# A four-layer graph network: second layer's projection and maxima rearranged, masks of the third attention shared between two engines

**Trace summary.** One profiled execution on the slowest core, in us unless ns is written; L12 is line 12 of the kernel. 1 busy time (PEld: TensorE's weight loads), 2 busy tenths in 40 slices (PEclk: granted clock), 3 DMA queues, 4 the chain that ended last, 5 costly groups with the idle time before them and its releaser, 6 DMA issues. The chain is left out here.

```text
span 1839.3 us, 19896 instructions
## 1 busy us (share of the span) xinstructions
PE 1503.7 (82%) x6700; PEld 609.1 (33%) x6700; DVE 1436.8 (78%) x1659; ACT 1219.5 (66%) x1424; POOL 212.8 (12%) x112
## 2 busy tenths in 40 slices
PE   6998877786687887588888888884996779999996
PEld 4664423332232222322222222232542233433333
DVE  5325469999839999799999999967676878788874
ACT  6665666764459999299999999983117934444432
POOL 0000058777300000000000000002002100000000
PEclk9999989999979999699999999995998989999998
DMA  9104522222222221244544555431446445565541
GB/s 345 48 1 188 203 65 68 66 70 70 80 86 77 92 92 46 95 149 172 172 157 161 172 170 169 148 116 49 184 161 225 163 126 172 160 173 171 169 129 46
DMA packets 84668, 239.24 MB, mean 130 GB/s; under 512 B 10627, under 2 KB 16910, under 8 KB 80718
## 3 DMA queue, kind: packets, MB, share of 16 engines
q1 hardware_dynamic: 84566, 237.96, 38.7%
HBM read 201.03 MB, written 36.90 MB: 129 GB/s over the span
## 5 line engine op out<-in xcount | busy, mean ns | idle before, releaser
L2412 ACT ACTIVATE l_U<-l_ps,l_e 128x1024 f32<-128x1024 f32 x96 | 106.8, 1112 | 141.2 <-PE l_ps L2315 141.2
L2326 PE MATMUL l_acc<-l_W,l_hW 128*128 128x512 f32 x384 | 187.4, 611 | 12.1 <-DVE l_W L2461 5.7
L1519 ACT ACTIVATE l_ps<-l_X,l_ad,l_per_head 128x1024 f32<-128x1024 f32 x160 | 192.4, 1203 | 4.9 <-DVE l_X L1555 4.9
L1308 ACT ACTIVATE l_t<-l_masked,l_ad 128x1024 bf16<-128x1024 f32 x180 | 180.9, 1257 | 0.0
L1530 ACT ACTIVATE l_E<-l_ps 128x1024 f32<-128x1024 f32 x160 | 163.2, 1020 | 14.5 <-PE l_ps L1474 13.3
L979 DVE TENSOR_TENSOR_SCAN l_hs<-l_dA,l_state,l_dBu 128x512 f32<-128x512 f32 x128 | 156.8, 1266 | 16.3 <-POOL l_dBu L719 7.4
L2461 DVE TENSOR_TENSOR l_W<-l_U,adjT 128x1024 f32<-128x1024 f32 x96 | 117.4, 1223 | 52.9 <-ACT l_U L2412 52.5
L719 POOL TENSOR_TENSOR l_dBu<-adjT,l_bc 128x1024 f32<-128x1024 f32 x64 | 150.3, 2354 | 54.6 <-DVE l_hs L979 39.8
L1485 PE MATMUL l_acc<-l_E,l_V 128*32 128x512 f32 x1024 | 136.4, 604 | 23.1 <-DVE l_sums L1569 9.9
L1474 PE MATMUL l_ps<-l_BT,ident_b 128*128 128x512 bf16 x512 | 153.7, 382 | 0.0
L1471 PE MATMUL l_ps<-l_rows,ident_b 128*128 128x512 bf16 x320 | 97.8, 387 | 48.1 <-ACT l_ps L1519 37.0
(11 more groups left out here) (375 smaller groups left out, 2654.9 us busy)
## 6 DMA issues: line engine op xcount, KB each, us to landing
l_BT<-adj_masks SPq DMA_DIRECT2D x128, 512.0 KB, 3.3
l_mk<-l_masks SPq DMA_DIRECT2D x96, 512.0 KB, 3.6
adjT<-in_adjT SPq DMA_DIRECT2D x16, 1024.0 KB, 5.6
l_bc<-l_b_rows SPq DMA_DIRECT2D x64, 256.0 KB, 3.1
l_masks<-l_mk SPq DMA_DIRECT2D x32, 512.0 KB, 3.7
adj_bf<-l_adj_b SPq DMA_DIRECT2D x32, 256.0 KB, 2.0
adj_masks<-l_mask SPq DMA_DIRECT2D x16, 512.0 KB, 2.9
l_BT<-l_masks SPq DMA_DIRECT2D x16, 512.0 KB, 4.1
```

Source lines behind the costliest of these rows:

```text
L1308: act.activation(out, masked[:, h % 2, half, :, :].rearrange("p q c -> p (q c)"), ACT.Identity, bias=ad[:, jb, h:h + 1]).then_inc(s_t, 1)
L1519: act.activation(ps[:, g % PR, :, :].rearrange("p q c -> p (q c)"), X[:, g % XR, :], ACT.Prelu, bias=ad[:, jb, h:h + 1], scale=of_heads["e ...
L2326: mm = pe.matmul(acc[:, q, :], hW[:, jb, :], W[:, g % 2, ds(q * CH, CH)], start=jb == 0, stop=jb == NB - 1, skip_group_check=True)
```

**Old kernel.**

| What | Value |
|---|---|
| profiled execution | 1841.11 us, span 1839.3 us |
| mean granted clock of TensorE over the span | 0.952 |
| TensorE, VectorE, ScalarE busy | 82%, 78%, 66% |
| start of the second layer's normalisation | 501.6 us |
| 550 to 610 us (maxima): ScalarE busy | all of it |
| 740 to 760 us: granted clock | 0.66, then 0.54 |
| 1500 to 1740 us (third attention): TensorE busy, clock | 57.0, 58.8, 58.0, 58.5 us of each 60; 1.00 |
| the same: VectorE busy | 47.9, 49.7, 51.0, 47.5 us of each 60 |
| third attention, steps in 1495 to 1770 us | 89, so 3.09 us each |
| pass over two bfloat16 tiles, 128x2048 (L1333) | 1218 ns |
| dBu on GpSimd, 128x1024 (L719) | 2354 ns |
| loads of a mask pair in the third attention, issue to landing | 3.6 us |

**Reference program.**

```python
h = jnp.maximum(_layernorm(x, axis=-1), 0.0); x = x + L1(h, adj)
# L1: relu(adj @ x @ gcn_w + gcn_b), norm, then a Mamba scan:
#   hst = exp(dt * A) * hst + dt * B * u ;  y = hst @ C
h = jnp.maximum(_layernorm(x, axis=-1), 0.0); x = x + L2(h, adj)
# L2, 8 heads of 16:
h = (x @ W.T).reshape(n, H, D)
a_src = jnp.einsum('nhd,hd->nh', h, attn_src)
a_dst = jnp.einsum('nhd,hd->nh', h, attn_dst)
attn = a_src[:, None, :] + a_dst[None, :, :]
attn = attn + adj_matrix[:, :, None] * edge_W[:, 0] + edge_b
mask = (adj_matrix > 0)[:, :, None]
attn = jnp.where(mask, attn, -jnp.inf)
attn = jnp.where(attn >= 0, attn, ALPHA * attn)
attn = jax.nn.softmax(attn, axis=1)
h_out = jnp.einsum('ijh,jhd->ihd', attn, h).reshape(n, H * D)
y = relu(layernorm(h_out @ fuse_W.T + fuse_b))
h = jnp.maximum(_layernorm(x, axis=-1), 0.0); x = x + L3(h, adj, adj)
# L3, each of 3 heads, then a GRU:
att = jnp.where(edge_adj > 0, e_plus[None, :], NEG_INF)
att = jnp.where(edge_adj < 0, e_minus[None, :], att)
att = jax.nn.softmax(att, axis=1)
return att * edge_adj @ hW
```

**Patch.**

- First layer: for the first of 512 columns VectorE itself forms dBu of step 0, and adds what does not need the logarithm before it waits for it.
- Second layer, projection: normalisation and projection are one block. W is multiplied with the attention vectors first, so that values and logit terms come from one product of 144 columns, and no projected h is kept. The mask and adjacency of block 0 are loaded during it.
- Maxima: TensorE starts when its head's scaled identity is ready; in block 0 head 7 is taken by VectorE too.
- Maxima's end: even heads are reduced by VectorE from PSUM; odd heads are copied to SBUF by ScalarE, and VectorE folds the four of them by halves (64, 32, 16, 8) and reduces the rest. The attention's rows (ND) are loaded and its exponential table is loaded in this block.
- Third attention: four tiles for the exponentials in place of three. In every second step VectorE adds M to the loaded mask in SBUF two steps ahead, and TensorE adds no mask. Two GRU weights are loaded late.

```diff
@@ layer1_ssm, GpSimd
                         g = q * DS + n
+                        if g == 0:
+                            continue
+                        if g == 1:
+                            pool.wait_ge(s_dBu, 1)
@@ layer1_ssm, VectorE
+                v.wait_ge(s_du, 1)
+                v.wait_ge(s_bc[0], 16)
+                v.tensor_tensor(dBu[:, 0, :, :], du[:, 0], row(bc[:, 0, :], CB), ALU.mult).then_inc(s_dBu, 1)
@@ layer2_project
-        normed_and_turned(k, "l2_", w, h, hT)
...
+                sp.dma_start(rows[:, :], k.masks[0]).then_inc(s_first, 16)
+                sp.dma_start(adj0[:, :], k.adj_b[0]).then_inc(s_first, 16)
...
+                def project(c):
+                    pe.wait_ge(s_hT, c + 1)
+                    pe.wait_ge(s_wx, 2)
+                    if c >= 2:
+                        pe.wait_ge(s_vc, c - 1)
+                        pe.wait_ge(s_ndc, c - 1)
+                    pe.matmul(nd[0:H2, c % 2, :], WN[:, :], hT[:, ds(c * CH, CH)], start=True, stop=True).then_inc(s_ndp, 1)
+                    for b in range(4 * c, 4 * c + 4):
+                        pe.matmul(vp[:, c % 2, b % 4 // 2, ds(b % 2 * FW, FW)], hT[:, ds(b * P, P)], WX[:, :], start=True, stop=True).then_inc(s_v, 1)
+
+                pe.wait_ge(s_w, 16 * LOADS)
+                pe.transpose(nd[:, 0, 0:D], WX[:, 0:D], k.ident[:, :]).then_inc(s_wt, 1)
+                turn(0)
+                pe.wait_ge(s_wc, 1)
                 pe.wait_ge(s_att, 3)
...
+                pe.matmul(nd[:, 1, 0:3 * H2], W[:, :], att[:, :], start=True, stop=True).then_inc(s_wa, 1)
+                for c in range(1, NC + 1):
+                    if c < NC:
+                        turn(c)
+                    project(c - 1)
@@ layer2_maxima
+        FIRST_VECTOR, FIRST_SCALAR = (2, 5, 7), (0, 1, 3, 4, 6)
...
-                pe.wait_ge(s_dw, 3 * H2)
...
+                            if jb == 0 and half == 0:
+                                pe.wait_ge(s_dw, 3 * (h + 1))
...
+            def _(sp):
+                for h in range(2):
+                    sp.dma_start(ND[h], nd_rows[h].partition_broadcast(P)).then_inc(s_as[h], 16)
...
-                for h in range(H2):
+                for h in DIRECT:
                     v.wait_ge(s_tr, h + 1)
...
+                    v.tensor_reduce(mx[:, h, :], rt[:, h % TURNED, :].rearrange("p (b q) -> p b q", q=P), AX_X, ALU.max).then_inc(s_red, 1)
+                halves = R[:, :, :].rearrange("p (g u) (b q) -> p g u b q", u=2, q=P)[:, :, 1, :, :]
+                v.wait_ge(s_kept, len(FOLDED))
+                for n, q in enumerate((64, 32, 16, 8)):
+                    if n:
+                        v.wait_ge(s_fold, n)
+                    v.tensor_tensor(halves[:, :, :, 0:q], halves[:, :, :, 0:q], halves[:, :, :, q:2 * q], ALU.max).then_inc(s_fold, 1)
...
+                for h in FOLDED:
+                    act.wait_ge(s_tr, h + 1)
+                    act.activation(R[:, h, :], rt[:, h % TURNED, :], ACT.Copy).then_inc(s_kept, 1)
+                act.preload_act_table(ACT.Exp)
@@ layer3_attend
-        MR, UR = 3, 3
+        MR, UR = 3, 4
...
+        BY_VECTOR = (0, 1)
+        by_vector = [bool(BY_VECTOR[g % len(BY_VECTOR)]) for g in range(GROUPS * NB)]
...
                 def mask(g):
                     h, half, jb = of(g)
+                    if by_vector[g]:
+                        return
...
+                def shift_mask(g):
+                    h, half, jb = of(g)
+                    if not by_vector[g]:
+                        return
+                    if jb == 0:
+                        v.wait_ge(s_m, 4 * h + 2 * half + 2)
+                    v.wait_ge(s_mks[g % MR], 16 * (g // MR + 1))
+                    bt = mk[:, g % MR, 1, :]
+                    v.tensor_tensor(bt, bt, M[:, ds(half * HALF, HALF)], ALU.add).then_inc(s_ms, 1)
...
                     if g + 1 < GROUPS * NB:
                         logits(g + 1)
+                    if g + 2 < GROUPS * NB:
+                        shift_mask(g + 2)
                     weighed(g)
```

More of the change, by code:

```diff
@@ L1130, in layer2 @@
         pick = k.sb(ctx, "l2_pick", [P, H2], BF16)
-        layer2_project(k, w, V, ad, srcn, nd_rows, of_heads, pick)
         cj = srcn
         bj = k.sb(ctx, "l2_bj", [P, NB, H2])
-        layer2_maxima(k, w, ad, srcn, rows, of_heads, cj, bj)
+        ND0 = k.sb(ctx, "l2_ND", [P, N])
+        ND = (ND0[:, :], k.x[:, :, :].rearrange("p b f -> p (b f)"))
+        s_as = [k.sem("l2_nd_rows%d" % n) for n in range(2)]
+        s_first = k.sem("l2_first_block")
+        with ExitStack() as c1:
+            adj0 = k.sb(c1, "l2_ab", [P, N], BF16)
+            layer2_project(k, w, V, ad, srcn, nd_rows, of_heads, pick, rows, adj0, s_first)
+            layer2_maxima(k, w, ad, srcn, rows, of_heads, cj, bj, adj0, s_first, ND, nd_rows, s_as)
         hout = k.sb(ctx, "l2_hout", [P, NB, D])
@@ L1137, in layer2, with layer2_project @@
         s_fw = k.sem("l2_fuse_weights")
-        layer2_attend(k, of_heads, V, ad, rows, nd_rows, hout, pick, cj, bj, fw, s_fw)
+        layer2_attend(k, of_heads, V, ad, rows, nd_rows, hout, pick, cj, bj, fw, s_fw, ND, s_as)
         layer2_fuse(k, hout, fw, s_fw)
-def layer2_project(k, w, V, ad, srcn, nd_rows, of_heads, pick):
+def layer2_project(k, w, V, ad, srcn, nd_rows, of_heads, pick, rows, adj0, s_first):
     with ExitStack() as ctx:
+        FW = D + 2 * H2
         h = k.sb(ctx, "l2_h", [P, NB, D])
@@ L1157, in layer2_project @@
+        s_st, s_mv, s_std, s_rs, s_sh, s_h, s_tr, s_hT = (k.sem("l2p_" + n) for n in ("stats", "moments", "std", "rstd", "shift", "normed", "turned", "hT"))
+        s_v, s_vc, s_ndp, s_ndc, s_nds = (k.sem("l2p_" + n) for n in ("V_product", "V", "nd_product", "nd_rows", "nd_stored"))
+        LOADS = len(w) + 1
         with k.block() as block, ExitStack() as pctx:
+            tr = k.ps(pctx, "l2_tr", [P, 2, CH])
+            vp = k.ps(pctx, "l2_vp", [P, 2, 2, CH])
+            nd = k.ps(pctx, "l2_nd", [P, 2, CH])
@@ L1158, in _ @@
             @block.sync
             def _(sp):
+                sp.dma_start(WX[:, 0:D], k.io["L2_WT"]).then_inc(s_w, 16)
+                for n in w:
+                    sp.dma_start(w[n][:, :], k.io[n] if len(k.io[n].shape) > 1 else k.io[n].partition_broadcast(P)).then_inc(s_w, 16)
                 sp.dma_start(k.x_kept, k.x[:, :, :]).then_inc(k.s_x_kept, 16)
-                sp.wait_ge(s_asc, 4)
-                sp.dma_start(nd_rows, asr[:, :]).then_inc(s_ass, 16)
+                sp.dma_start(rows[:, :], k.masks[0]).then_inc(s_first, 16)
@@ L1170, in _ @@
             @block.tensor
             def _(pe):
[L1172 to L1177, removed]
@@ L1178, in _, with turn @@
-                pe.wait_ge(s_att, 3)
[L1179 to L1184, removed]
+                def turn(c):
+                    if c >= 2:
+                        pe.wait_ge(s_hT, c - 1)
+                    for b in range(4 * c, 4 * c + 4):
+                        pe.wait_ge(s_h, b + 1)
+                        pe.transpose(tr[:, c % 2, ds(b % 4 * P, P)], h[:, b, :], k.ident[:, :]).then_inc(s_tr, 1)
@@ L1187, in _, with deviation @@
             def _(act):
[L1188 to L1193, removed]
+                act.preload_act_table(ACT.Sqrt)
+                def deviation(c):
+                    act.wait_ge(s_mv, 4 * c + 4)
+                    act.activation(std[:, chunk_of(c)], mv[:, chunk_of(c), 1], ACT.Sqrt, bias=k.eps[:, :]).then_inc(s_std, 1)
@@ new lines, in keep, with keep_nd @@
+                def keep(c):
+                    act.wait_ge(s_tr, 4 * c + 4)
+                    act.activation(hT[:, ds(c * CH, CH)], tr[:, c % 2, :], ACT.Copy).then_inc(s_hT, 1)
+                def keep_nd(c):
+                    act.wait_ge(s_ndp, c + 1)
+                    act.activation(ndS[:, ds(c * CH, CH)], nd[0:H2, c % 2, :], ACT.Copy).then_inc(s_ndc, 1)
+                deviation(0)
+                for c in range(NC + 2):
+                    if c + 1 < NC:
+                        deviation(c + 1)
+                    if c < NC:
+                        act.wait_ge(s_sh, c + 1)
+                        for b in range(4 * c, 4 * c + 4):
+                            act.activation(h[:, b, :], k.x[:, b, :], ACT.Relu, bias=k.shift[:, b:b + 1], scale=k.rstd[:, b:b + 1]).then_inc(s_h, 1)
+                    if c == 0:
+                        act.wait_ge(s_wt, 1)
+                        act.activation(W[:, :], nd[:, 0, 0:D], ACT.Copy).then_inc(s_wc, 1)
+                    if 1 <= c <= NC:
+                        keep(c - 1)
+                    if c >= 2:
+                        keep_nd(c - 2)
@@ L1221, in _, with scaled, attention_weights @@
-                v.wait_ge(s_att, 1)
-                v.scalar_tensor_tensor(att[:, 2 * H2:], att[:, 0:H2], -1.0, inv, ALU.mult, ALU.mult).then_inc(s_att, 1)
+                def scaled(c):
+                    v.wait_ge(s_std, c + 1)
```

(140 more changed lines are left out.)

121 lines of the change are left out of this document (57 added, 64 removed).

**Outcome.** The kernel now needs 1.5% less time.

The kernel after takes 1817.27 us, median of four runs (1816.09 to 1818.58), against 1845.48 us before (1844.18 to 1847.06, four runs): ratio 0.9851, 95% interval 0.9838 to 0.9863. That is 28.2 us, or 25.3 to 29.9 us by the interval.

What follows compares the result with a forecast made beforehand. Each of four places had its own limit: engines taking turns, VectorE's serial reductions at the maxima's end, TensorE then VectorE in the third attention. Gains of 14.5 + 8 + 6 + 2 = 30.5 us gave 1816 us, range 1804 to 1830 us.

Steps and rivals of the forecast that it cites:

- Normalisation and projection joined: Second layer's start: joining both removes the 6.25 us product, its four copies and their second pass, the rest overlapping; 9 us gained.
- Start of the maxima: Second layer: masks loaded beneath normalisation and projection, and work starting with the first head's identity, gain 4 us.
- A head moved to VectorE in the first block: Maxima of the second layer, first block: one head moved to VectorE gains about 1.5 us.
- Maxima's end: Second layer: four reductions (9.2 us) beside ScalarE's copies, new folds about 5 us; 3 us gained, small moved steps included.
- the wait for ND: After the maxima's reductions: the 5.16 us wait for the third stage's rows goes, 5 us gained.
- Third attention: Last layer: half the mask products leave TensorE; VectorE, at about 3.0 us a step, becomes the limit; 6 us gained.
- The strongest way to the other side: Third attention: shifted masks wait for loads, 0.4 us for each of 96 steps, ending at 1855 us; chance of slower 0.03.
- First layer: First layer's scan: it starts about 2 us earlier, counted as 2 us gained.

**Why the prediction was right, and where its steps missed.**

I had forecast 1816 us, 30.5 us gained, with a range of 1804 to 1830 us; it is 1817.27 us, 28.2 us gained. Several of the terms missed, high and low, and nearly cancelled, so that the sum came so near is in part luck.

**Where the gain is.** With the whole last layer put back the kernel took 1824.05 us, 20.0 us under the kernel before on the same chip: the rearranged second layer, with the earlier scan of the first, is the main cause of the outcome. With only the masks of the third attention put back on TensorE it took 1824.23 us against 1817.27 us: the shared masks are worth 7.0 us by these medians. The kernel after was timed in another series than these two; with the masks shared but three exponential tiles, timed beside them, the kernel took 1817.84 us, 6.2 us under the whole last layer put back. In the traces the second layer's 18 us lie in three places: 5.5 us in normalisation and projection, 4.1 us before the maxima's first operation, 8.7 us between the first turned maximum and the first exponential.

**Normalisation and projection joined: 9 us forecast, 5.5 us measured.** The mechanism was right: the block lasted 29.8 us and lasts 24.3 us. I had counted the removed work as if the chain would close without a rest. VectorE and TensorE waited for the last small weight until 504.6 us, and the first rows of h came 7.2 us after the start; with the attention weights formed later they came at 3.5 us, yet the block was only 0.8 us shorter (23.5 us, and 23.8 to 24.9 us in five more profiles without that edit), as TensorE then did more of its work at 1.2 GHz (clock 0.50 until 512.5 us). And the store of the logit rows, hidden before, now ends the block: VectorE is idle 1.5 us before the barrier. What is left, some 1.2 us, is not settled.

**Start of the maxima: 4 us forecast, 4.1 us measured.** From the barrier to ScalarE's first operation it was 6.85 us and is 2.76 us, by masks that lie ready and an identity per head.

**A head moved to VectorE in the first block: 1.5 us forecast, none measured.** From ScalarE's first operation there to its first one of the next block it is 12.4 us before and 12.5 us after. TensorE starts earlier now and its products stay at 0.63 us each until 530.2 us, 3.2 us after ScalarE's first operation, where before they were down to 0.38 us 1.0 us after it; ScalarE waits 0.59 us before its second operation, 0.59 us before its third and 0.65 us before its first of the next block, where before it waited 0.30 us once. The load was taken from an engine that TensorE then kept waiting.

**Maxima's end: 3 us forecast for reductions and small steps, 5 us for the wait for ND; 8.7 us measured, divided otherwise.** From the first transposition to the first small step after the reductions it was 21.8 us and is 18.4 us; with all eight heads reduced on VectorE again, but three turned tiles and the preparing steps moved ahead, it was 19.7 us. So folding gives 1.3 us and the tiles and moved steps 2.1 us. The steps to the row transposition are 1.8 us shorter. The ND wait of 5.16 us ended as a 4.29 us wait for TensorE, which zeroes PSUM at 1.2 GHz (2.72 us for six products): removing the last of several waits uncovers the next. From the attention's start to VectorE's first operation it was 4.8 us and is 2.8 us, 2.0 us gained, and 1.2 us more come by the masks that no longer queue behind ND. The exponential's table, loaded ahead of time at 735.86 us, is loaded once more at the attention's start (1.28 us from 747.79 us, as from 764.20 us before); it costs nothing there, as ScalarE then waits until 751.91 us for VectorE.

**Third attention: 6 us forecast; 9.5 us in the traces, 7.0 us timed.** I argued that TensorE was the limit and that VectorE, at 3.0 us a step, would become it. By my own figures that is 3.09 less 3.0 us for 96 steps, 8.6 us, and not the 6 us I put down. The step is 3.00 us (3.10 before), but not for that reason: neither engine is full all the time, with TensorE busy 55.3 to 56.6 us and VectorE 54.7 to 57.5 us of each 60. VectorE's passes follow each other 0.09 us sooner than their listed lengths say: with all masks on it the three passes took 2.93 us, gapless, and the kernel 1827.62 us; with half of them they need about 2.64 us (1.20 + 1.14 + half of 0.60). Most of the difference to 3.00 us lies in the steps after a change of half, where heads are divided and added: nine steps of 2.64 us would be 23.8 us, and they take 29.2 us. Over the 16 steps of a half (mean of the last five halves, us between starts of the weighing):

| Steps | before | masks shared |
|---|---|---|
| 0 to 8: sums kept, divided, turned, added | 28.7 | 29.2 |
| 9 to 15: M spread and hW projected for the next | 21.2 | 19.2 |

All of the gain falls where TensorE has the extra products of spreading and projecting; where VectorE has extra updates, the added pass costs 0.32 us at step 6 and as much at step 8 (2.61 us before, 2.93 us after). The fourth exponential tile, which I gave no term, does nothing alone: from the first weighing to the copy of the last denominators it is 298.8 us before and 299.2 us with four tiles and all masks on TensorE. With the masks shared it is 293.3 us with three tiles and 290.2 us with four, so the tile adds 3 us there, though the medians (1817.84 and 1817.27 us) do not show them. Of the 9.5 us at VectorE's last weighing, 8.6 us are left when the last denominators are copied (1792.87 us before, 1767.69 us after), as TensorE still has its products of the last steps to do. Another 2.1 us went by the GRU's first sigmoid: its first three pairs of products took 2.04, 1.91 and 1.58 us at a clock of 0.53, against 1.10, 1.02 and 1.02 us before. That leaves 6.5 us, near the 7.0 us timed.

**The strongest way to the other side did not come.** I had named the shifted masks waiting for their loads, 0.4 us a step. VectorE waited 0.6 us for them in 45 passes. (0.4 us for each of 96 steps on top of 1816 us would also have been 1854 us, not the 1855 us I gave.)

**First layer: 2 us forecast.** The scan's first pass starts 3.2 us earlier, 1.0 us of which is there before the changed code; at the second layer's start 1.6 us are left. The head start is partly given back while VectorE scans. One pair of profiles does not fix this term: in six more kernels with the same first layer the second one starts at 498.2 to 501.5 us.

**Profiled and timed difference.** The spans differ by 22.5 us and the medians by 28.2 us. In the profiled execution of before TensorE was at or near full clock in two stretches of the last layer where it was at half in the one of after, 2.9 and about 2 us. The times of the kernel before go with its mean granted clock: of 14 more executions the three at 0.951 or 0.952 took 1839.62, 1840.64 and 1842.19 us, the eleven at 0.946 to 0.950 took 1844.01 to 1847.02 us, and the profiled one had 0.952. That the two stretches are what differs is not shown. A part of the 28.2 us may therefore be clock: the kernel after had 0.948 to 0.952 in its four runs, and at 0.952 it took 1816.09 us, 23.5 to 25 us under the executions of before with that clock. The Trainium skill ("TensorE: Matmul & The Clock Gate", section "What's actually happening") says that one kernel meets a different number of matmuls at the lower clock from run to run; this case agrees as far as the mean granted clock tells: 0.946 to 0.952 over the executions of the kernel before.

**What to carry to other kernels.**

When a wait is removed, look for the second-last event that it hid: here the zeroing of PSUM and a store at a block's end took over at once, and less than half of a 5.16 us wait was gained at the first operation. Work moved between two nearly full engines should be priced by phase and not by the mean step: half the mask products moved gave 2 us in the seven steps of a half in which TensorE was crowded, and cost 0.5 us in the other nine. A buffer that is worth nothing alone can be worth something beside another change, and a stretch of the trace shows it where the whole time does not. For an engine without gaps take the distance between starts in the timeline, not the sum of listed lengths, and attribute a gain by putting one part back and timing it, since two profiled spans can differ by several us through the clock alone.

**What was not expected of the hardware.**

VectorE's consecutive passes start 0.08 to 0.10 us before the listed end of the one ahead: 1.29, 0.69 and 1.22 us passes begin 1.19, 0.60 and 1.14 us apart. The Trainium skill ("VectorE: DVE Perf Modes", section "The DRAIN you can't avoid") has a VectorE operation wait until the pipeline is empty, and adds that one that is not held starts earlier; the trace agrees with the latter, by the numbers above.

ScalarE copied a turned head of 128x2048 bfloat16 from PSUM to SBUF in 1.88 us while VectorE reduced one in 2.29 us, and the four folds over 4096, 2048, 1024 and 512 elements took 4.73 us on VectorE.

TensorE began the GRU at a clock of 0.53 in the kernel after, and its first products took as long (up to 1191 ns) with three exponential tiles and with the attention weights formed later; with the last layer put back, with all masks on TensorE, with all of them on VectorE and with eight heads reduced they took 667 ns at most. What decides it is open, as the last of these has the same third attention as the kernel after.
